# Attention with routed experts: transposes of x, hidden units of the experts and the mean row rearranged

**Profiler page.** One profiled execution on the slowest core, in us unless ns is written; L12 is line 12 of the kernel. 1 busy time (PEld: TensorE's weight loads), 2 busy tenths in 40 slices (PEclk: granted clock), 3 DMA queues, 4 the chain that ended last, 5 costly groups with the idle time before them and its releaser, 6 DMA issues.

```text
span 1031.3 us, 15567 instructions
## 1 busy us (share of the span) xinstructions
PE 1018.6 (99%) x5276; PEld 869.5 (84%) x5276; DVE 720.1 (70%) x934; ACT 548.0 (53%) x964; POOL 522.3 (51%) x422
## 2 busy tenths in 40 slices
PE   8999999999999999999999999999999999999997
PEld 6788888888888888888888888899999999999996
DVE  5786485478475477576467576788888778888874
ACT  4336555346364255455245455476665566666563
POOL 0073345555356365266374578644455444455544
PEclk9999999999999999999999999999999999999999
DMA  7700012411143401143301143799999999999983
GB/s 247 282 4 1 31 67 97 163 42 63 49 176 107 169 31 52 60 175 113 130 24 52 62 150 136 232 265 275 245 280 255 245 270 270 240 252 274 247 225 41
DMA packets 157305, 157.27 MB, mean 152 GB/s; under 512 B 69688, under 2 KB 120376, under 8 KB 155208
## 3 DMA queue, kind: packets, MB, share of 16 engines
q1 hardware_dynamic: 146856, 129.33, 41.7%
q0 software_dynamic: 10400, 27.31, 10.7%
HBM read 115.42 MB, written 41.21 MB: 152 GB/s over the span
## 4 chain that ended last, share of the span: by engine, by line
PE 81%; DVE 1%; ACT 0%; issue 0%; POOL 0%; POOLq 0%; DVEq 0%; ACTq 0%
PE ps L1281 27%; PE ps L1283 27%; PE ps L1282 27%; PE ps L1322 1%; DVE xr_part L892 0%; PE ps L1412 0%; PE ps L1428 0%; POOL h_lo L1242 0%; DVE pT_lo L720 0%; POOLq L60 0%; DVE xr L904 0%; DVE xr_part L889 0%; DVE xe_lo L1007 0%; ACT ps L569 0%; ACT wu_hi L533 0%
## 5 line engine op out<-in xcount | busy, mean ns | idle before, releaser
L720 DVE TENSOR_TENSOR wu_lo<-w_raw,wu_hi 128x1024 fp32r<-128x1024 f32 x128 | 187.6, 1494 | 25.3 <-ACT wu_hi L533 24.6
L1242 POOL TENSOR_TENSOR h_lo<-hsq,h_hi 128x512 fp32r<-128x512 f32 x64 | 101.2, 1583 | 167.1 <-DVE hsq L1058 167.1
L569 ACT ACTIVATE ps<-prob_t 32x256 f32<-32x256 f32 x368 | 139.4, 379 | 22.7 <-DVE prob_t L942 18.3
L1281 PE MATMUL ps<-xe_hi,wu_hi 128*128 128x256 f32 x512 | 144.9, 283 | 0.3 <-DVE xe_lo L1007 0.3
L1283 PE MATMUL ps<-xe_hi,wu_lo 128*128 128x256 f32 x512 | 144.9, 283 | 0.0
L1282 PE MATMUL ps<-xe_lo,wu_hi 128*128 128x256 f32 x512 | 144.9, 283 | 0.0
L533 ACT ACTIVATE wu_hi<-w_raw 128x1024 fp32r<-128x1024 f32 x128 | 129.7, 1047 | 0.0
L603 ACT ACTIVATE prob<-ps,neg_max 128x1024 f32<-128x1024 f32 x32 | 35.7, 1117 | 141.7 <-DVE neg_max L935 141.7
L675 ACT ACTIVATE relu<-ps 128x512 f32<-128x512 f32 x64 | 38.3, 599 | 121.3 <-PE ps L1283 121.3
L1281 PE MATMUL ps<-v_hi,pT_hi 128*128 128x512 f32 x256 | 101.7, 397 | 0.9 <-DVE pT_lo L720 0.7
L1281 PE MATMUL ps<-wu_hi,h_hi 128*128 128x512 f32 x256 | 99.9, 390 | 0.6 <-POOL h_lo L1242 0.6
(11 more groups left out here) (190 smaller groups left out, 2374.2 us busy)
## 6 DMA issues: line engine op xcount, KB each, us to landing
w_raw<-in_L_cond_w_key SPq DMA_DIRECT2D x64, 512.0 KB, 7.4
w_raw<-in_L_cond_w_value SPq DMA_DIRECT2D x64, 512.0 KB, 5.5
g_row<-gate_slots SPq DMA_DIRECT2D x16, 514.0 KB, 5.5
x_in<-in_x SPq DMA_DIRECT2D x8, 1024.0 KB, 5.1
x<-in_x SPq DMA_DIRECT2D x4, 2048.0 KB, 8.5
out<-x SPq DMA_DIRECT2D x4, 2048.0 KB, 9.7
xrow<-xk_slots SPq DMA_DIRECT2D x64, 128.0 KB, 6.0
gate_rows<-xr SPq DMA_DIRECT2D x25, 256.0 KB, 2.0
```

The source lines that it names most:

```text
L569: op = nc.scalar.activation(out, in_, ACT.Copy)
L720: tt(out, in_, hi_part.bitcast(F32), ALU.subtract).then_inc(done, 1)
L1242: tt(h_lo[:, 2 * g:2 * g + 2, :].rearrange("p f n -> p (f n)"), hsq[:, g % 2, :], h_hi[:, 2 * g:2 * g + 2, :].rearrange("p f n -> p (f n)" ...
L1281: nc.tensor.matmul(out, l_hi, r_hi, start=start, stop=False)
```

**Timings so far.**

| what | before |
|---|---|
| time, median of 3 runs | 1032.85 us |
| the profiled execution | 1033.05 us, span 1031.3 us |
| TensorE busy | 99% of the span |
| VectorE, ScalarE, GpSimd busy | 70%, 53%, 51% |
| TensorE busy from 230 to 400 us and from 760 to 860 us | 169.89 of 170 us, 100.00 of 100 us |
| VectorE busy in the same stretches | 110.48 us, 81.89 us |
| mean row, one fp32 matmul (two records) | 1.02 us |
| matmul of 256 columns in the experts | 283 ns, one starts each 0.12 us |
| matmuls from 800 to 900 us | 472 of 256 columns, 192 of 512 columns |
| granted TensorE clock | 0.999 |

**Reference program.**

```python
# first layer, per batch; the condition part is one row for all queries
X = jnp.concatenate([X1e, X2], axis=-1)
Q2, K2, V = X2 @ Wq2 + bq2, X2 @ Wk2 + bk2, X @ Wv + bv
A = softmax(Q2 K2^T * s) - alpha * softmax(A1)     # A1 is constant over keys: a mean of V
x = x + A @ V
# second layer
xk = x + (xprev - x) * time_maa_k                   # xprev: x one token earlier
xr = x + (xprev - x) * time_maa_r
expert_in = scatter of xk by token id (16 experts, 256 slots each)
h = jnp.square(jax.nn.relu(jnp.einsum('ecd,edf->ecf', expert_in, w_key)))
expert_out = jnp.einsum('ecf,efd->ecd', h, w_value)
r = jax.nn.sigmoid(jnp.einsum('btd,ed->bte', xr, w_recept))
x = x + r * expert_out[slot]
```

**Patch.** Five things are changed. The second half of x of batches 1 to 3 is loaded in blocks of 32 columns and transposed by VectorE beside the z tiles; the first half is transposed by TensorE from the tile of the residual, so that it needs no load of its own. Scores take the key halves in the other order, and at batch ends moves go from ScalarE to VectorE and the shifted rows come later. The mean row is two fp32r passes over a split of dx, and alpha is multiplied behind them. In the experts one matmul multiplies wu_hi by xe_hi and xe_lo side by side, into a bank of 512 columns, and a second one adds wu_lo by xe_hi to the first half; ScalarE copies the second half out, VectorE adds the two, and ScalarE makes relu and both squares. The last expert goes through its two output tiles in another order.

```diff
+    X_BESIDE_Z = ((), (0, 1), (2,), (3,))
-        xe_hi = sb("xe_hi", [P, DC, CAP], F32R)
-        xe_lo = sb("xe_lo", [P, DC, CAP], F32R)
+        xe = sb("xe", [P, DC, 2, CAP], F32R)
+        xe_hi, xe_lo = xe[:, :, 0, :], xe[:, :, 1, :]
+        def h_banks(g):
+            k = (2, 0, 4, 2)[g]
+            return ps[:, k:k + 2, :]
-        def act_moves(i):
-            return ACT_MOVES if i else 8
+        def ends(b, i):
+            return i == J - 1 and b < B - 1
+
+        def act_moves(b, i):
+            return 8 if i == 0 or ends(b, i) else ACT_MOVES
...
+            def load_blocks(b, s):
+
+                h = half(1)
+                rows = A["x"][b].rearrange("(s k j) (c a i) -> s a k (j c) i", s=4, k=32, a=4, i=32)[s]
+                for a in range(4):
+                    sp.dma_start(x_in_flat[32 * a:32 * a + 32, s * D:(s + 1) * D].rearrange("k (q i) -> k q i", i=32),
+                                 rows[a][:, h * JH * DC:(h + 1) * JH * DC, :]).then_inc(ld_xb, 16)
...
+                    if i == 1:
+                        act.wait_ge(vsum_step, (2 * J - 1) * (b + 1))
+                        if b:
+                            act.wait_ge(xr_sub, J * b - JH)
+                        hi(dx_hi[:], dx[:], dx_hi_ok)
...
-                    nc.scalar.activation(relu[:, g % 2, :], ps[:, 2 + g, :], ACT.Relu).then_inc(relu_ok, 1)
+                    nc.scalar.activation(relu[:, g % 2, :].rearrange("p (f n) -> p f n", f=2),
+                                         h_banks(g)[:, :, CAP:2 * CAP], ACT.Copy).then_inc(lo_copied, 1)
+                    unit_split(e, KU + g, first)
+                    act.wait_ge(sum_ok, KU * e + g + 1)
+                    nc.scalar.activation(relu[:, g % 2, :], relu[:, g % 2, :], ACT.Relu).then_inc(relu_ok, 1)
                     act.wait_ge(relu_ok, KU * e + g + 1)
                     hi(h_hi[:, 2 * g:2 * g + 2, :].rearrange("p f n -> p (f n)"), relu[:, g % 2, :], h_hi_ok,
                        func=ACT.Square)
-                    unit_split(e, KU + g, first)
+                    if not first or g >= 2:
+                        act.wait_ge(h_lo_ok, KU * e + g - 1)
+                    nc.scalar.activation(hsq[:, g % 2, :], relu[:, g % 2, :], ACT.Square).then_inc(hsq_ok, 1)
...
+            def x_block_transpose(b, c):
+                dve.wait_ge(ld_xb, 16 * 16 * b)
+                dve.wait_ge(tr_lo, TR(b, c) + 1)
+                nc.vector.transpose(tr_bank(TR0 + DC + c).rearrange("p (t s k) -> p t s k", t=JH, s=4),
+                                    x_in[:].rearrange("p s (t c i) -> p t s c i", t=JH, c=DC)[:, :, :, c, :]
+                                    ).then_inc(tr_done, 1)
...
-                    if k0 == 0 and c == 1:
+                    if k0 == 0 and b:
+                        for k in X_BESIDE_Z[c]:
+                            x_block_transpose(b, k)
+                        for k in X_BESIDE_Z[c]:
+                            x_lo(b, 1, k)
+                    elif k0 == 0 and c == 1:
                         x_split(b, 1)
...
-                    if i and s + 2 >= LAG and s < NT - 2:
+                    if i and s + 2 >= LAG and s < NT - 2 and not ends(b, i):
                         shifted_rows(s + 2 - LAG)
...
+                    if i == 1:
+                        dve.wait_ge(dx_hi_ok, b + 1)
+                        lo(dx_lo[:], dx[:], dx_hi[:], dx_lo_ok)
+                    if ends(b, i):
+                        shifted_rows(s + 2 - LAG)
...
-                    dve.wait_ge(relu_ok, KU * e + g + 1)
-                    if not first or g >= 2:
-                        dve.wait_ge(h_lo_ok, KU * e + g - 1)
-                    stt(hsq[:, g % 2, :], ps[:, 2 + g, :], 0.0, relu[:, g % 2, :], ALU.max, ALU.mult
-                        ).then_inc(hsq_ok, 1)
+                    dve.wait_ge(lo_copied, KU * e + g + 1)
+                    part = relu[:, g % 2, :].rearrange("p (f n) -> p f n", f=2)
+                    tt(part, h_banks(g)[:, :, 0:CAP], part, ALU.add).then_inc(sum_ok, 1)
                     unit_split(e, KU + g)
...
-                                                 x_in[:, t, c * P:(c + 1) * P], ident[:])
+                                                 (tile(b, JH * half(p) + t) if b else x_in[:, t, :])[:, c * P:(c + 1) * P],
+                                                 ident[:])
...
-                    if p == 0 and t == 1:
+                    if b == 0 and p == 0 and t == 1:
                         transpose_x(b, 1, False)
...
-                for k in range(2):
+                for k in (1, 0):
...
-                pe.wait_ge(vsum_step, (2 * J - 1) * (b + 1))
-                pe.wait_ge(mean_ok, 1)
-                nc.tensor.matmul(row_ps, mean_w[:], dx[:], start=True, stop=True).then_inc(row_done, 1)
+                pe.wait_ge(dx_lo_ok, b + 1)
+                nc.tensor.matmul(row_ps, mean_w[:], dx_hi[:], start=True, stop=False)
+                nc.tensor.matmul(row_ps, mean_w[:], dx_lo[:], start=False, stop=True).then_inc(row_done, 1)
...
-                    if not first:
-                        pe.wait_ge(hsq_ok, KU * (e - 1) + g + 1)
-                    elif g == 2:
-                        pe.wait_ge(g_out, NT)
+                    if g == KU - 1:
+                        pe.wait_ge(sum_ok, KU * e + 1)
+                    elif not first:
+                        pe.wait_ge(sum_ok, KU * e if g == 0 else KU * (e - 1) + g + 1)
+                    elif g:
+                        pe.wait_ge(g_out, NT - 2 + g)
...
-                            op = mm3(ps[:, 2 + g, f * CAP:(f + 1) * CAP], wu_hi[:, g, at:at + P], wu_lo[:, g, at:at + P],
-                                     xe_hi[:, c, :], xe_lo[:, c, :], c == 0, c == DC - 1)
+
+                            def hi_pass(start, stop):
+                                return nc.tensor.matmul(both, wu_hi[:, g, at:at + P],
+                                                        xe[:, c, :, :].rearrange("p k n -> p (k n)"),
+                                                        start=start, stop=stop)
+
+                            if c == 0:
+                                hi_pass(True, False)
+                            op = nc.tensor.matmul(both[:, 0:CAP], wu_lo[:, g, at:at + P], xe_hi[:, c, :],
+                                                  start=False, stop=False)
+                            if c:
+                                op = hi_pass(False, c == DC - 1)
...
-                for t in range(CT):
-                    for f in range(FC):
+                for t, chunks in ((0, range(0, 6)), (1, range(0, 2)), (0, range(6, FC)), (1, range(2, FC))):
+                    for f in chunks:
```

More of the change, by code:

```diff
@@ L69, in build @@
         ident = sb("ident", [P, P], F32)
-        mean_w = sb("mean_w", [P, P], F32)
+        mean_w = sb("mean_w", [P, P], F32R)
         mk_row = sb("mk_row", [P, D], F32)
@@ L76, in build @@
         id_row = sb("id_row", [P, 2, CT, 2], I32)
+        with ExitStack() as room:
+            dx_lo = alloc(room)("dx_lo", [P, D], F32R)
         dx = sb("dx", [P, D], F32)
         b_row = sb("b_row", [P, D], F32)
+        with ExitStack() as room:
+            dx_hi = alloc(room)("dx_hi", [P, D], F32R)
         x_before = sb("x_before", [P, D], F32)
@@ L213, in gate_bank @@
             return ps[:, 1 if n >= L and (L - n) % 2 else 5, :]
+        ld_xb = sem("ld_xb")
         ld_wqk = [sem(f"ld_wqk{i}") for i in range(2 * DC)]
@@ L225, in build @@
         misc_done, misc_ok, u_ok = sem("misc_done"), sem("misc_ok"), sem("u_ok")
-        mean_ok, wv_hi_ok, wv_lo_ok, crow_ok, crow_stored = (
-            sem(n) for n in ("mean_ok", "wv_hi_ok", "wv_lo_ok", "crow_ok", "crow_stored"))
+        wv_hi_ok, wv_lo_ok, crow_ok, crow_stored = (
+            sem(n) for n in ("wv_hi_ok", "wv_lo_ok", "crow_ok", "crow_stored"))
+        dx_hi_ok, dx_lo_ok = sem("dx_hi_ok"), sem("dx_lo_ok")
         cond_rows = sem("cond_rows")
@@ L249, in build @@
         h_done, relu_ok, h_hi_ok, h_lo_ok = sem("h_done"), sem("relu_ok"), sem("h_hi_ok"), sem("h_lo_ok")
+        lo_copied, sum_ok = sem("lo_copied"), sem("sum_ok")
         y_done, ry_ok, r_ok = sem("y_done"), sem("ry_ok"), sem("r_ok")
@@ L358, in slots_view @@
         def slots_view(xe):
-            return xe[:].rearrange("p c (s k) -> p c s k", k=32)
+            return xe.rearrange("p c (s k) -> p c s k", k=32)
         def tile(b, j):
@@ L424, in gate_row @@
                 load_gate_row(n)
-            load_half(0, 1, TR(0, 3))
+            sp.wait_ge(tr_done, TR(0, 3) + 1)
+            sp.dma_start(x_in_flat, x_v[0][:, half(1) * JH * D:(half(1) + 1) * JH * D]).then_inc(ld_x, 16)
             sp.dma_start(wv2_raw[:], A["Wv"][D:2 * D, :].rearrange("(c p) e -> p c e", p=P)).then_inc(ld_wv2, 16)
@@ L430, in _ @@
             sp.dma_start(crow_dram, crow4[:]).then_inc(crow_stored, 16)
-            load_half(1, 0, TR(0, 7))
             sp.wait_ge(u_ok, 1)
@@ L438, in _ @@
             load_residual(1)
```

(67 more changed lines are left out.)

**Forecast.** TensorE was taken to bound the kernel throughout, with ScalarE and VectorE becoming the limit in the experts. 1032.85 - 7 (attention) + 4 (experts' loop) - 1 (last expert) gave about 1029 us, range 1019 to 1038 us.

**After the run.** About level: a run takes 0.21% less time than it did.

| what | before | after |
|---|---|---|
| time, median of 16 runs each | 1032.97 us | 1030.96 us |
| ratio after to before, 95% interval | | 0.9979 (0.9973 to 0.9986) |
| the profiled execution, its span | 1033.05 us, 1031.3 us | 1034.49 us, 1032.7 us |
| TensorE busy | 1018.6 us | 1012.3 us |
| ScalarE busy, VectorE busy | 548.0 us, 720.1 us | 608.4 us, 702.3 us |

The change makes the kernel 0.2% faster. The profiled execution after is one of the longer ones: its first row maximum, which marks where the query tiles begin, comes at 48.48 us instead of 46.27 us, and some eight matmuls around 490 us start 0.42 us apart instead of 0.23 us. There the granted clock reads 0.50, which is the lower of its two levels, 1.2 GHz; up to 487.7 us TensorE had waited 1.77 us. So the stages are compared by distances inside them, not by the whole span.

A forecast was written before the change was run, and what follows sets the result against it.

The forecast's parts named there:

- the far end of the range: Whole kernel: 1038 us, reached if the experts' loop takes 23.3 us and adds 12 us.
- Attention gains 7 us: Attention: 48 of 128 transposes leaving TensorE bring 5.7 us, the mean row 2 us; counted as 7 us gained.
- the mean row: Attention: it shrinks from 1.02 us to about two passes of 0.23 us, 2 us over four batches.
- VectorE is 65% busy: Attention: VectorE, 65% busy, gains about 3 us of block transposes per batch.
- The loop of ScalarE and VectorE closes in 22.7 us and costs the experts 4 us: Experts: handovers make a loop above TensorE's 22.0 us and the present 22.42 us, losing about 4 us over some 14 periods.
- TensorE's period falls to 22.0 us: Experts: hidden matmuls fall from 11.5 to 11.1 us, so TensorE's period falls from 22.42 us to 22.0 us.
- The last expert's new order brings under 1 us: Last expert: the new order of its output is worth under 1 us, counted as 1 us in the sum.
- The strongest way to the other side: Experts: sums stretch beside GpSimd's h_lo or handovers cost more; a 23.3 us loop adds 12 us, ending at 1038; slower overall 0.24.

**Why the prediction was right and wrong.**

The main cause of the measured outcome, only 2.0 us less, is that the change frees 3.9 us of TensorE's time in the experts and 5.4 us in attention (measured with the batch ends as they were), and that new waits take 7.0 us of this back: 4.6 us at the three batch ends and 2.4 us between the first and the second expert. In the experts 32 pairs of matmuls, 512 and 256 columns, take the place of 32 triples of 256 columns. That takes TensorE from 22.42 to 22.13 us per expert, 3.9 us over the 14 periods behind the second expert (313.9 to 310.0 us). The step from the first to the second expert takes 2.4 us more (22.50 to 24.89 us), since TensorE waits there: 1.22 us for wu_lo, the lo part of the second expert's weights, and about 0.4 us three times in the first expert's output. From the first row maximum, where the query tiles begin, to the first expert the kernel gains 0.8 us (618.5 us before, 617.7 us in a kernel that differs from the changed one only behind that point; the traced execution of the changed kernel took 618.9 us, 1.3 us of it in some eight matmuls around 490 us at a granted clock of 0.50). From the last expert to the end it loses 0.3 us. The sum is -3.9 + 2.4 - 0.8 + 0.3 = -2.0 us. With the experts' change alone in the kernel before, the time was 1032.35 us against 1033.4 us measured beside it, about half of it (interval 0.1 to 2.0 us less).

The prediction, 1029 us and faster, had the direction, and the time lay in its range. That it came so near was luck, for two terms missed in opposite ways: attention gained 6.2 us less than counted, and the experts, first step included, came out 5.5 us better (1.5 us gained, where a loss of 4 us was counted). By its own terms the far end of the range would be 1037 us rather than 1038 us.

- *Attention gains 7 us: failed; it gained 0.8 us.* The two sources were there: 16 transposes left TensorE in each of three batches, and the mean row brings 0.43 us in each of the last three batches (14.58 to 14.15 us from the third to the fourth row maximum). What I left out was the order of VectorE at the batch ends, which the change also moves. The shifted rows (x mixed with the token before) now stand ahead of the four xT_lo, the lo parts of the next batch's transposed x, and TensorE waits 1.74 to 1.77 us for these before its first z tile, three times. With the change of the batch ends undone (the shifted rows back ahead of the lo part of the probabilities, and 12 of the 16 copies of transposed probabilities on ScalarE) the wait was gone, a batch took 155.97 us instead of 157.66 us, and the kernel took 1026.15 us. The stretch from the first row maximum to the first expert was then 5.4 us shorter than before, of the 7 us counted; with the change as it is, 0.8 us. My step "VectorE is 65% busy", a share of a stage, said nothing of the one moment at which xT_lo is due.
- *The 7 us were also too many.* For the mean row I set a duration, 1.02 us for two overlapping records, against two distances between starts of 0.23 us. By distances the old row cost about 0.86 us (1.09 us from its start to the second matmul behind it, less 0.23 us), so 0.4 us goes and not 0.56 us; and in the first batch nothing goes (11.78 to 11.79 us), since TensorE waits 0.4 us there for the split of dx. Behind the block transposes, the lo part of the last z tile comes late too: with the batch ends undone TensorE's weight load waits 0.5 us for it, three times, and in the kernel before not once. What the other order of the key halves brings was not run by itself.
- *The loop of ScalarE and VectorE closes in 22.7 us and costs the experts 4 us: failed; the mechanism was there, its size was off.* It is a closed loop, each engine waiting for the other, but it takes 22.02 us. (The terms as I wrote them, 12.8, 2 and 8.6 us and a sum of 0.7 us, make 24.1 us; 22.7 us comes out only without the first group's copy and weight split, about 1.4 us, which lie ahead of the sum.) ScalarE's 3.2 us per group measured 3.14 us; VectorE's series from the split of the rows to the first sum, 8.6 us in the trace of before, measured 8.13 us, mostly since the split of the rows took 1.23 us instead of 1.57 us. So the loop just hides behind TensorE's 22.13 us. With ScalarE's second square left out, the period stayed at 22.14 us, and ScalarE waited 5.34 us for TensorE: TensorE sets it.
- *TensorE's period falls to 22.0 us: nearly right.* It fell to 22.13 us. I had priced a pair at 0.227 + 0.12 = 0.347 us; the first and the last start of an expert's hidden matmuls lie 11.02 us apart, which with the last one's 0.24 us is 0.352 us for each of 32 pairs.
- *Nothing was said of the first expert: missed; it cost 2.4 us.* There VectorE's program has the transpose of the second expert's rows ahead of the first sum, and that transpose waits 2.78 us for a DMA. Before, VectorE waited there too (3.43 us), but the square that stood behind it led only to h_lo, the lo part of the hidden units, and h_lo had time. Now ScalarE's relu and both squares stand behind VectorE's sum: it waits 3.26 us, and with it everything up to the second expert's weights. With the transpose moved behind the second group, the step took 22.22 us and the kernel 1028.03 us.
- *The last expert's new order brings under 1 us: no gain seen.* From the start of the last expert to the end of the span it is 30.19 us before and 30.45 us after.

The strongest way to the other side that I named, sums that stretch beside GpSimd's h_lo, didn't happen: a sum took 0.68 to 0.69 us with h_lo running beside it.

**What to carry to other kernels.**

Work that is moved off the bounding engine brings something only if each operand is ready when that engine comes to it: follow the fixed program order of the helper engine to the instruction that the bounding engine waits for, rather than its busy share, and look at what other engines do beside it at that moment. When an operation that ended a side chain becomes a link in the middle of the chain, look at what stands ahead of it in its engine's order, above all a wait for a DMA. And where two engines hand work to each other, add up the whole loop and set it beside the bound's period; here 22.02 us against 22.13 us left 0.11 us.

**What the hardware showed that I had not expected.**

The shifted rows took 2.6 us in their old place and 4.7 us in the new one; those 2.1 us are more than the 1.74 us that TensorE waits behind them. Their product with mr_row took 0.69 us before and 1.67 us after, where GpSimd's own product (323.37 to 325.00 us) ran beside it; with the old order back it took 0.69 us again. The sum of a PSUM tile and an SBUF tile took 0.69 us at 811.10 us, though GpSimd's h_lo ran from 810.74 to 812.04 us. The Trainium skill, "SBUF — State Buffer", section "SBUF: two separate sides", says that a VectorE operation with two SBUF inputs and a GpSimd operation that reads SBUF lock each other out of a shared pair of ports; both observations agree with it.

The splits of the weights show the same. Before, one that began at 810.41 us, just behind the start of h_lo on GpSimd (810.29 to 811.58 us), took 2.25 us; after, it begins at 812.05 us, when h_lo has ended, and takes 1.23 us. All splits of this kind together fell from 187.6 to 152.4 us, so VectorE's busy time fell from 720.1 to 702.3 us although it took over transposes.

A pair of a 512-column and a 256-column matmul took 0.352 us on TensorE, 0.005 us more than the two distances that each had among its like, 0.227 and 0.12 us. What the difference comes from stays open; it is worth 0.15 us per expert.
